# Attention values product: fp32 in four 32-column groups, against five fp32r matmuls per head

## The diff under test

The mixed probabilities and V are kept in fp32, with no halves. The 165 keys are cut into blocks of 83 and 82, for V, for the mixing and for the values product. Each head's output goes to one of four groups of 32 columns of the array, two heads to a group: V is laid out with zeros so that the even and the odd head of a pair add up in 32 partitions. Heads 0 to 7 fill all four groups, heads 8 to 11 two of them. Per image that is 24 fp32 products, ordered so that successive ones go to different groups, all in slot 4 of the next image's step; before they were spread over slots 3, 4 and 0. ScalarE evacuates the first block of keys, VectorE the second. The output of attention is split in two copies and two subtractions rather than three and three.

```diff
-HB = DR // DH
-VW = DR
+VW = 32
+HB = VW // DH
 VZ = H * VW + VW - DH
+KB = -(-S // 2)
+KEYS = (slice(0, KB), slice(KB, S))
...
-        v = sb("v", [128, 2, 2, D])
-        vz_hi, vz_lo = sb("vz_hi", [NT, VZ], F32R), sb("vz_lo", [NT, VZ], F32R)
-        vz_r2, vz_rlo = sb("vz_r2", [128, VZ], F32R), sb("vz_rlo", [128, VZ], F32R)
+        v = sb("v", [KB, 2, 2, D])
+        vz = sb("vz", [KB, 2, VZ])
...
-        a_hi, a_lo = sb("a_hi", [NT, 2, H * SQ], F32R), sb("a_lo", [NT, 2, H * SQ], F32R)
-        a_r = sb("a_r", [128, 2, H * SQ], F32R)
+        am = sb("am", [KB, 2, 2, H * SQ])
...
-        def win(t, a, b):
-
-            return t[a:b, VW - DH:].rearrange("p (g w) -> p g w", w=VW)[:, :, 0:DH]
+        def win(t):
+
+            return t[:, :, VW - DH:].rearrange("p b (g w) -> p b g w", w=VW)[:, :, :, 0:DH]
...
-                if j == 1 and has(i - 1):
-                    src = v[:, 1 - pa, 0, :].rearrange("p (g d) -> p g d", d=DH)
-                    src_r = v[0:NC, 1 - pa, 1, :].rearrange("p (g d) -> p g d", d=DH)
-                    pool.wait_ge(s_vzc, 3 * i)
-                    pool.tensor_tensor(win(vz_lo, 0, NT), src, f(win(vz_hi, 0, NT)), ALU.subtract).then_inc(s_vz, 1)
-                    pool.tensor_tensor(win(vz_rlo, 0, NC), src_r, f(win(vz_r2, 0, NC)), ALU.subtract).then_inc(s_vz, 1)
...
-                    act.activation(mixed(a_hi[:, pn, :], ja), mix_bank(ps_m[ja % 2], ja, 0, NT), ACT.Copy).then_inc(s_ahi, 1)
-                    act.activation(mixed(a_r[0:NC, pn, :], ja), mix_bank(ps_mr[ja % 2], ja, HALF, HALF + NC), ACT.Copy
-                                   ).then_inc(s_ahi, 1)
+                    act.activation(mixed(am[:, pn, 0, :], ja), mix_bank(ps_m[0][ja % 2], ja, 0, KB), ACT.Copy).then_inc(s_a0, 1)
                 if j == 1 and has(i - 2):
                     act.wait_ge(s_av, i - 1)
                     wait(act, s_pr, i - 2)
-                    for k, dst in enumerate((o[0][0:DR, 0:S], o[0][DR:DM, 0:S], o[2][0:DR, 0:S])):
-                        act.activation(dst, ps_o[0:DR, k * SE:k * SE + S], ACT.Copy).then_inc(s_ohi, 1)
+                    act.activation(o[0][:, 0:S], ps_o[:, 0:S], ACT.Copy).then_inc(s_ohi, 1)
+                    act.activation(o[2][0:DR, 0:S], ps_o[0:DR, SE:SE + S], ACT.Copy).then_inc(s_ohi, 1)
                 if j == 1 and has(i - 1):
                     wait(act, s_av, i - 1)
                     act.wait_ge(s_v, 2 * i)
-                    src_r = v[0:NC, 1 - pa, 1, :].rearrange("p (g d) -> p g d", d=DH)
-                    act.activation(win(vz_hi, 0, NT), v[:, 1 - pa, 0, :].rearrange("p (g d) -> p g d", d=DH), ACT.Copy
-                                   ).then_inc(s_vzc, 1)
-                    act.activation(win(vz_r2, 0, NC), src_r, ACT.Copy).then_inc(s_vzc, 1)
-                    act.activation(win(vz_r2, 64, 64 + NC), src_r, ACT.Copy).then_inc(s_vzc, 1)
+                    for k in range(2):
+                        act.activation(win(vz)[:, k], v[:, 1 - pa, k, :].rearrange("p (g d) -> p g d", d=DH), ACT.Copy
+                                       ).then_inc(s_vz, 1)
...
-                    dve.wait_ge(s_ahi, 2 * (GROUPS * n + ja) + 2)
-                    dve.tensor_tensor(mixed(a_lo[:, pn, :], ja), mix_bank(ps_m[ja % 2], ja, 0, NT),
-                                      f(mixed(a_hi[:, pn, :], ja)), ALU.subtract).then_inc(s_alo, 1)
-                    dve.tensor_tensor(mixed(a_r[64:64 + NC, pn, :], ja), mix_bank(ps_mr[ja % 2], ja, HALF, HALF + NC),
-                                      f(mixed(a_r[0:NC, pn, :], ja)), ALU.subtract).then_inc(s_alo, 1)
+                    dve.wait_ge(s_m, GROUPS * n + ja + 1)
+                    if ja == 0:
+                        wait(dve, s_av, n - 1)
+                    dve.tensor_copy(mixed(am[0:S - KB, pn, 1, :], ja), mix_bank(ps_m[1][ja % 2], ja, 0, S - KB)
+                                    ).then_inc(s_a1, 1)
                 if j == 1 and has(i - 2):
-                    dve.wait_ge(s_ohi, 3 * (i - 1))
-                    for k, (dst, hi) in enumerate(((o[1][0:DR, 0:S], o[0][0:DR, 0:S]), (o[1][DR:DM, 0:S], o[0][DR:DM, 0:S]),
-                                                   (o[2][DR:2 * DR, 0:S], o[2][0:DR, 0:S]))):
-                        dve.tensor_tensor(dst, ps_o[0:DR, k * SE:k * SE + S], f(hi), ALU.subtract).then_inc(s_olo, 1)
+                    dve.wait_ge(s_ohi, 2 * (i - 1))
+                    dve.tensor_tensor(o[1][:, 0:S], ps_o[:, 0:S], f(o[0][:, 0:S]), ALU.subtract).then_inc(s_olo, 1)
+                    dve.tensor_tensor(o[2][DR:, 0:S], ps_o[0:DR, SE:SE + S], f(o[2][0:DR, 0:S]), ALU.subtract
+                                      ).then_inc(s_olo, 1)
                 if j == 2 and has(i + 1):
                     dve.wait_ge(s_vmm, i + 2)
                     wait(dve, s_vz, 2 * i)
-                    dve.tensor_tensor(v[:, 1 - pa, 0, :], ps_q[:, 0:D], bv[:], ALU.add).then_inc(s_v, 1)
-                    dve.tensor_tensor(v[0:NC, 1 - pa, 1, :], ps_q[0:NC, D:2 * D], bv[0:NC, :], ALU.add).then_inc(s_v, 1)
+                    for k in range(2):
+                        dve.tensor_tensor(v[:, 1 - pa, k, :], ps_q[0:KB, k * D:(k + 1) * D], bv[0:KB, :], ALU.add
+                                          ).then_inc(s_v, 1)
...
-                wait(pe, s_alo, 2 * (GROUPS * i + j - 1))
-                for bank_, rows, cols in ((ps_m[b], NT, slice(0, NT)), (ps_mr[b], HALF + NC, slice(NT - HALF, S))):
+                wait(pe, s_a0, GROUPS * i + j - 1)
+                wait(pe, s_a1, GROUPS * i + j - 1)
+                for bank_, keys in zip(ps_m, KEYS):
                     for n, t in enumerate(group_tiles(j)):
-                        last = pe.matmul(bank_[0:rows, n * HQ:(n + 1) * HQ], ex[0:HQ + 1, j % EX, n, cols], kron[:],
-                                         start=True, stop=True)
+                        last = pe.matmul(bank_[b][0:keys.stop - keys.start, n * HQ:(n + 1) * HQ],
+                                         ex[0:HQ + 1, j % EX, n, keys], kron[:], start=True, stop=True)
                 last.then_inc(s_m, 1)
 
-            def values(i, pa, g_range):
-
-                for g in g_range:
-                    gg, at = g % HB, g // HB * SE
-                    w = slice(g * VW + VW - DH * (gg + 1), g * VW + VW - DH * (gg + 1) + DR)
-                    c = slice(g * SQ, g * SQ + SE)
-                    out = ps_o[0:DR, at:at + SE]
-                    pe.matmul(out, vz_hi[:, w], a_hi[:, pa, c], start=(gg == 0), stop=False)
-                    pe.matmul(out, vz_lo[:, w], a_hi[:, pa, c], start=False, stop=False)
-                    pe.matmul(out, vz_hi[:, w], a_lo[:, pa, c], start=False, stop=False)
-                    pe.matmul(out, vz_r2[0:64 + NC, w], a_r[0:64 + NC, pa, c], start=False, stop=False)
-                    last = pe.matmul(out, vz_rlo[0:64 + NC, w], a_r[0:64 + NC, pa, c], start=False,
-                                     stop=(gg == HB - 1))
+            def values(pa):
+
+                for heads, at in ((range(0, 8), 0), (range(8, H), SE)):
+                    for odd in range(2):
+                        for k, keys in enumerate(KEYS):
+                            rows = keys.stop - keys.start
+                            for g in heads[odd::2]:
+                                w = slice(g * VW + VW - DH * (odd + 1), g * VW + VW - DH * (odd + 1) + VW)
+                                p = (g - heads[0]) // 2 * VW
+                                last = pe.matmul(ps_o[p:p + VW, at:at + SE], vz[0:rows, k, w],
+                                                 am[0:rows, pa, k, g * SQ:g * SQ + SE], start=(odd + k == 0),
+                                                 stop=(odd + k == 2))
                 return last
 
             def slot(i, u, j):
@@ -698,22 +687,20 @@
                 n, _, jm = ago(i, u, j, 2)
                 if has(n):
                     mix(n, jm)
-                if j == 0 and has(i - 2):
-                    values(i - 2, pa, range(9, H)).then_inc(s_av, 1)
                 if j == 1 and has(i + 1):
                     pe.wait_ge(s_k, 2 * (i + 2))
-                    product(pe, ps_q[0:NT, 0:D], x, wv, slice(0, NT), slice(0, D), True)
-                    product(pe, ps_q[0:NC, D:2 * D], x, wv, slice(NT, S), slice(0, D), True).then_inc(s_vmm, 1)
+                    product(pe, ps_q[0:KB, 0:D], x, wv, slice(0, KB), slice(0, D), True)
+                    product(pe, ps_q[0:KB, D:2 * D], x, wv, slice(KB, SE), slice(0, D), True).then_inc(s_vmm, 1)
                 if j == 2 and has(i - 2):
-                    pe.wait_ge(s_olo, 3 * (i - 1))
+                    pe.wait_ge(s_olo, 2 * (i - 1))
                     product(pe, ps_o[0:NT, 0:D], o, wo, slice(0, NT), slice(0, D), True)
                     product(pe, ps_o[0:NC, D:2 * D], o, wo, slice(NT, S), slice(0, D), True).then_inc(s_pr, 1)
-                if j == 3 and has(i - 1):
-                    pe.wait_ge(s_alo, 2 * GROUPS * i)
```

(24 more changed lines are left out.)

## What the kernel has to compute

```python
attn = jnp.einsum('bhqd,bhkd->bhqk', q, k)
attn = jnp.einsum('bhqk,hg->bgqk', attn, Wl) + bl[None, :, None, None]
attn = jax.nn.softmax(attn, axis=-1)
attn = jnp.einsum('bhqk,hg->bgqk', attn, Ww) + bw[None, :, None, None]
out = jnp.einsum('bhqk,bhkd->bqhd', attn, v).reshape(B, S, D)
return out @ Wproj + bproj
```

## The kernel as it stood

| | before |
|---|---|
| median of 3 runs | 2737.37 us (2736.7 to 2738.78) |
| profiled execution | 2735.62 us, span 2733.8 us |
| granted TensorE clock, mean | 0.986 |
| TensorE matmuls busy | 2655.0 us, 97% |
| TensorE weight loads busy | 2565.0 us, 94% |
| VectorE busy | 2018.8 us, 74% |
| ScalarE busy | 1357.1 us, 50% |
| GpSimd busy | 866.5 us, 32% |

### One profiled run, no edit

The page is one execution under the profiler, slowest core; times in us unless marked ns, Lnnn a source line. Parts: engine busy times, 40 slices in busy tenths (PEclk is TensorE's granted clock), DMA queues, the critical chain, the costliest instruction groups (busy, mean ns, idle before and its releaser), DMA issues. The chain is left out here.

```text
span 2733.8 us, 64723 instructions
## 1 busy us (share of the span) xinstructions
PE 2655.0 (97%) x21632; PEld 2565.0 (94%) x21632; DVE 2018.8 (74%) x5986; ACT 1357.1 (50%) x4367; POOL 866.5 (32%) x1888
## 2 busy tenths in 40 slices
PE   8699999999999999999999999789999999999998
PEld 7599999999999999999999999679999999999997
DVE  4687787787787787787787787576676767666764
ACT  2366666666666666666666666533333333333331
POOL 2354454454454454554554554300000000000000
PEclk9799999999999999999999999899999999999999
DMA  5011000000000000000000000011110100110100
GB/s 158 10 36 56 17 13 15 17 13 15 17 13 15 17 13 15 17 13 15 16 13 15 16 13 15 23 24 26 26 31 19 31 24 26 30 26 24 27 19 24
DMA packets 83043, 64.97 MB, mean 24 GB/s; under 512 B 7882, under 2 KB 82586, under 8 KB 82978
## 3 DMA queue, kind: packets, MB, share of 16 engines
q1 hardware_dynamic: 81922, 63.06, 8.6%
q0 software_dynamic: 1056, 1.07, 0.1%
HBM read 46.06 MB, written 18.04 MB: 23 GB/s over the span
## 5 line engine op out<-in xcount | busy, mean ns | idle before, releaser
L496 ACT ACTIVATE at_ex<-at_bank,at_shift 120x165 f32<-120x165 f32 x1088 | 419.0, 393 | 255.7 <-POOL at_shift L423 252.3
L668 PE MATMUL at_bank<-co_kron,at_ex 121*128 121x120 f32 (+1 forms) x4352 | 527.9, 270 | 0.0
L668 PEld LDWEIGHTS at_bank<-co_kron,at_ex 121*128 121x128 f32 (+1 forms) x4352 | 500.9, 180 | 0.0
L657 PE MATMUL at_bank<-at_kt,at_qg 128*120 128x166 f32 x2176 | 491.4, 307 | 6.4 <-DVE at_qg_r L626 5.8
L658 PE MATMUL at_bank<-at_kt_r,at_qg_r 128*120 128x166 f32 x2176 | 485.6, 305 | 0.0
L904 ACT ACTIVATE ex_act_g<-ex_bank 128x480 f32<-128x480 f32 x264 | 150.8, 571 | 610.0 <-PE ex_bank L94 610.0
L429 POOL TENSOR_TENSOR at_ex<-at_ex,at_scale 120x495 f32<-120x495 f32 (+1 forms) x384 | 371.0, 966 | 156.5 <-DVE at_scale L576 156.5
L1027 DVE TENSOR_TENSOR ex_hid<-ex_act_g,ex_bank 128x480 f32<-128x480 f32 x264 | 171.5, 650 | 265.2 <-ACT ex_act_g L904 264.7
L658 PEld LDWEIGHTS at_bank<-at_kt_r,at_qg_r 128*120 128x120 f32 x2176 | 353.6, 184 | 0.0
L594 DVE TENSOR_TENSOR at_a_lo<-at_bank,at_a_hi 128x360 fp32r<-128x360 f32 (+1 forms) x384 | 189.2, 493 | 216.1 <-ACT at_a_r L508 215.8
L657 PEld LDWEIGHTS at_bank<-at_kt,at_qg 128*120 128x120 f32 x2176 | 340.2, 184 | 7.4 <-DVE at_qg_r L626 6.4
(11 more groups left out here) (218 smaller groups left out, 7010.9 us busy)
## 6 DMA issues: line engine op xcount, KB each, us to landing
ex_h<-h_scratch SPq DMA_DIRECT2D x22, 360.0 KB, 3.9
ex_hres<-h_scratch SPq DMA_DIRECT2D x22, 360.0 KB, 3.9
out<-ex_y SPq DMA_DIRECT2D x88, 90.0 KB, 1.7
em_x<-in_xT SPq DMA_DIRECT2D x32, 216.0 KB, 2.6
at_tok<-in_txt SPq DMA_DIRECT2D x64, 96.0 KB
at_res<-in_txt SPq DMA_DIRECT2D x64, 96.0 KB
h_scratch<-at_hout SPq DMA_DIRECT2D x64, 96.0 KB
at_tok<-h_scratch SPq DMA_DIRECT2D x64, 27.8 KB
```

The costliest lines, as they stand in the source:

```text
L496: last = act.activation(ex[0:HQ, j % EX, k, :], ps_s[b][0:HQ, k * SE:k * SE + S], ACT.Exp, bias=shift[:, b, k:k + 1], accum_out=total[:, b ...
L657: pe.matmul(out, qg[:, pa, t * HQ:(t + 1) * HQ], kt[:, pa, :], start=True, stop=False)
L668: last = pe.matmul(bank_[0:rows, n * HQ:(n + 1) * HQ], ex[0:HQ + 1, j % EX, n, cols], kron[:], start=True, stop=True)
```

## On the chip

New time over old: 0.9361, so faster.

The changed kernel takes 2561.97 us, the median of four runs (2559.25 to 2564.19), against 2737.03 us for the kernel before in the same comparison: a ratio of 0.9361, with a 95% interval of 0.9344 to 0.9377. That is 175 us less. The prediction was 2655 us, with a range of 2580 to 2725 us.

A forecast was written before the change was run, and what follows sets the result against it. TensorE was taken to bound attention: values product 4.9 us out, 3.7 in (3.5 + 0.2), so 1.2 us per image, 77 us over 64 images, to 2660 us; V projection may add a few. Predicted 2655 us, range 2580 to 2725.

The forecast's parts named there:

- no overlap: Values product, rival: column groups do not overlap, 6.7 + 0.2 us instead of 4.9 per image, 2865 us; no separate chance.
- The bound: Attention stage: TensorE, busy for all of 1000 us, bounds it and should remain the bound after the change.
- the small stalls: TensorE in the attention stage: small stalls expected where short slots follow each other; no size given.
- The step that failed: Values product: instructions issued in order, so only a product's second overlaps the next one's first; 3.5 us per image.
- 25 half products: Values product: 24 fp32 products, overlapped in order, make 25 half products of 0.14 us, 3.5 us per image.
- changing the shape of the array: TensorE around the values product: 0.2 us per image allowed for changing the array's shape twice.
- The other case: Values product: all four groups overlap fully, burst 2.5 us, time about 2585 us; no chance given.
- its own sum: Values product: 4.9 - 3.7 = 1.2 us gained per image, 77 us over 64 images, to 2660 us.
- allowed a few: V projection: its narrower weight loads may add a few more us to the gain.
- the factor of 64: Attention stage: a microsecond TensorE gains per image is 64 us of the time, if no other engine catches up.
- off the path: Evacuations: VectorE loses one of two per group, about 0.5 us each, 3 us per image; ScalarE as much.

## Afterwards

### Why the prediction had the right direction and too small a gain

**The main cause.** The kernel became 175 us faster, from 2737.0 to 2562.0 us, because its values product takes 2.39 us of TensorE per image instead of 4.94, and that works only because matmuls for different 32-column groups run side by side. With the same 24 products sent to one column group, the burst took 6.92 us and the kernel 2850.6 us, slower than the kernel before and near the 2865 us that the prediction gave for no overlap. Overlap is therefore the whole gain, and more.

**The bound: right.** The prediction said that TensorE bounds the attention stage, so that each microsecond per image counts 64 times. TensorE was busy for all of 1000 us in the middle before, and after the change it was busy for all but 0.4 of the 1300 us from 200 to 1500 us, so the small stalls that the prediction expected did not come. The transposes (L721 before, L708 after) mark an image. From those of the first image to those of the last, the time fell from 1605.6 to 1445.6 us, 160 of the 174.4 us by which the spans of the two profiled executions differ. It is 2.59 us per image in the steady part: 2.5 of the values product and 0.1 of the V projection, which is cut into blocks of 83 and 83 tokens instead of 128 and 37 (1.07 us for its ten matmuls before, 0.96 after).

**The step that failed: the order in which matmuls start.** The prediction took them to start strictly in the order of the program. The two instructions of an fp32 product need the same column group, so it let only the second of one product overlap the first of the next: 25 half products of 0.14 us, 3.5 us, and 0.2 us for changing the shape of the array, 3.7 in all. The trace of the changed kernel has four starts within 20 ns, one for each group, and the next four about 0.15 us later; the burst takes 2.39 us in all. The difference, 1.3 us per image, is 84 us of time, nearly all of the 93 us between 2655 and 2562. The Trainium skill (TensorE: Matmul & The Clock Gate, "The mechanism") calls matmuls "pc-monotone in start AND end"; that rule would give the burst of 3.5 us, and the measurement decides against it here. With the products of a head's two blocks of keys issued in a row to one group, the next group's first product started 13 ns after the first, ahead of one that stood before it in the program, and the kernel took 2562.6 us (one run). Strict order would have given, by the same way of counting, a burst of 5.3 us and some 2745 us there.

**How far that reaches.** With four matmul instructions (two products) in a row for each group all four groups still ran together (burst 2.42 us). With eight in a row the next group began only when the fifth of the first started, so three were still waiting; two groups ran at a time, the burst was 4.23 us and the kernel took 2674.8 us (one run). A place for three waiting matmuls per group would explain both; no run varied the number further, so that stays a reading and is not shown.

**The other case was named.** The prediction priced full overlap of the four groups at a burst of 2.5 us and 2585 us, beside its own sum and with no chance given, and put the lower end of the range at 2580 us. The kernel was 23 us faster than that. Some 10 us of it are the values product, which fell by 2.55 us per image and not by 2.4, and some 7 us the V projection, for which the prediction allowed a few. The rest is in the next point.

**The ends of the stage: in part left out of the sum.** Some 14 us of the gain lie outside the stretch between the first and the last transposes. Over 4 of them come before it. Before attention starts VectorE clears its tiles; the longest of them belongs to the halves that the change drops. In the timeline of VectorE before it was this instruction of 3.46 us, and after it the clearing of V's one tile at 70.22 is the last:

```profile
74.69 3.46 DVE L550 MEMSET at_a_r<- 128x4080 f32 x1 [0.80 <-issue]
```

```profile
70.22 0.72 DVE L538 MEMSET at_vz<- 83x800 f32 x1 [0.23 <-issue]
```

The first transposes of attention start at 84.5 us before and 80.1 us after. With the second evacuations left out of the kernel before, but this clearing kept, they start at 84.4 us. The other 10 us come after the last transposes: the way from there to the first down product of the experts fell from 134.3 to 121.3 us, and from there to the end the kernel took 3 us more. Most of the 13 us is again the shorter values product, which the factor of 64 had in it: 225 of the 3840 instructions of that product lie behind the last transposes before, 192 of 3072 after, that is 3.75 and 4 images, or 18.5 and 9.6 us. With all products in one group, whose burst is 4.53 us longer, the same way took 139.8 us, 18.5 us more, so four bursts count there in full. The remaining 4 us may come from the earlier place of the burst in the step; no run tried that.

**The evacuations: the load was off the path, the chain was not.** Evacuations are the copies of the mixed probabilities out of TensorE's output banks. The prediction said that VectorE and ScalarE each lose 3 us per image off the path. With only the second evacuation of each group left out of the kernel before, on both engines, an image still took 25.72 us and the kernel 2731.1 us, so the relief brought nothing where TensorE bounds. But at the new pace an arrangement like the old one costs 44 us: with two evacuations on each engine and VectorE behind ScalarE's copy the changed kernel took 2606.3 us. TensorE then waited in each image, 0.38 us more before the logits, for the exponentials, and 0.16 us more before the transposes, for GpSimd. With both evacuations still doubled but no such wait of VectorE it took 2562.2 us, at the same load of VectorE per image. So what had to go was the wait of one engine for the other. By the list of waits it delays the maxima, the shifts, the exponentials and then the logits that reuse their bank; this order is read from the trace, and only its first link was removed by itself. The prediction counted busy time alone, and had this chain stayed it would have missed it.

### What to carry to other kernels

Small products of TensorE that each fill 32 columns are worth packing into different column groups even as fp32: price them by the rounds in which all groups run, and check with everything in one group what the overlap is worth. Issue no long row of matmuls to one group; two products in a row cost nothing here, four in a row cost 113 us. When the bounding engine gets faster, look at the chains between the others rather than at their busy shares: an evacuation that waits for another engine's evacuation can be the next bound while both engines still have idle time.

### What was not expected of the hardware

- Matmuls for different column groups pass one that waits: in one burst groups 0 to 3 started at 0, 7, 14 and 20 ns, though each product has two instructions. With two products in a row per group, group 0's second product started at 306 ns, and group 1's first, which stood behind it in the program, at 13 ns. The Trainium skill (TensorEngine Tiling (Array Packing), "Key Properties") says that tiles operate independently, in weight loads and matmuls alike; the traces agree, with eight weight loads in the first 0.15 us beside four matmuls.
- A round of four fp32 matmuls of 166 columns, one per column group, takes 0.14 us, the same as a round of one. Four moving streams of fp32 cost nothing over one here.
- Changing the width of the array is cheap: the first logits product after the burst takes 0.38 us (1114.75 to 1115.13), where the others take 0.28 us from start to start.
